# A graph network on one core: the head weights' high/low split on GpSimd, and a narrower wait for the first key projection

## What was changed

GpSimd makes the splits of all heads but the first: in the heads it waits for the first scores of head g and splits the weights of head g+1, and at a border it waits for the last product with W1. Its new loop stands behind its coefficient loop. VectorE keeps the split of the very first head. The first key piece at a border waits for its own four `y_lo` tiles; the wait for eight now stands before the second.

```diff
@@ -308,6 +308,16 @@
         assert NLN % 4 == 0
 
 
+        def split_weights(eng, g, m, name, per):
+
+            eng.wait_ge(s[name], per * (g + 1))
+            eng.sem_inc(s["gate"], 1)
+            eng.tensor_copy(w_hi[:, m], wqkv[:, m]).then_inc(s["w_hi"], 1)
+            eng.wait_ge(s["w_hi"], 2 * g + 1 + m.start // 2)
+            eng.sem_inc(s["gate"], 1)
+            eng.tensor_tensor(w_lo[:, m], wqkv[:, m], w_hi[:, m].bitcast(F32), ALU.subtract
+                              ).then_inc(s["w_split"], 1)
+
         def ln_base(i):
             return NT + NLN * i
 
@@ -546,6 +556,22 @@
                                    ).then_inc(s["coef_done"], 1)
                 pool.wait_ge(s["coef_done"], m + 1)
 
+
+            def split_head(g):
+                split_weights(pool, g, slice(0, 2), "wqk_in", 64)
+                pool.wait_ge(s["v_ready"], 3 * g + 1)
+                pool.sem_inc(s["gate"], 1)
+                split_weights(pool, g, slice(2, 3), "wv_in", 32)
+
+            with pool.Fori(0, NB) as i:
+                with pool.Fori(0, NH - 1) as h:
+                    pool.wait_ge(s["qk"], NT * (i * NH + h) + 1)
+                    pool.sem_inc(s["gate"], 1)
+                    split_head(i * NH + h + 1)
+                with pool.If(i < NB - 1):
+                    pool.wait_ge(s["w1_ps"], NP * (i + 1))
+                    pool.sem_inc(s["gate"], 1)
+                    split_head(i * NH + NH)
 
             pool.wait_ge(s["x1_out"], 16 * NT)
             pool.wait_ge(s["lnT_ready"], ln_base(NB))
@@ -997,9 +1023,10 @@
                             scale_bias("D", st["D"], 4)
                         if st.get("E") == NT - 2:
                             pe.wait_ge(s["w_split"], 2 * NH * (i + 1) + 1)
-                            pe.wait_ge(s["y_low"], NT * (i + 1) + YCHUNKS[1][0] + YCHUNKS[1][1])
+                            pe.wait_ge(s["y_low"], NT * (i + 1) + YCHUNKS[0][1])
                             kq_piece(0, 0)
                             pe.wait_ge(s["x_added"], NLN * (i + 1))
+                            pe.wait_ge(s["y_low"], NT * (i + 1) + YCHUNKS[1][0] + YCHUNKS[1][1])
                             kq_piece(0, 1)
                         if st.get("E") == NT - 1:
                             kq_piece(1, 0)
@@ -1226,20 +1253,6 @@
                 dve.tensor_tensor(y_lo(t), ps_tt[bk][:, 0:KC * P].rearrange("p (k c) -> p k c", k=KC)[:, :, 0:TR],
                                   yT_hi[:, :, t * TR:(t + 1) * TR].bitcast(F32), ALU.subtract).then_inc(s["y_low"], 1)
 
-            def split_weights(g, m, name, per):
-
-                dve.wait_ge(s[name], per * (g + 1))
-                dve.tensor_copy(w_hi[:, m], wqkv[:, m]).then_inc(s["w_hi"], 1)
-                dve.wait_ge(s["w_hi"], 2 * g + 1 + m.start // 2)
-                dve.tensor_tensor(w_lo[:, m], wqkv[:, m], w_hi[:, m].bitcast(F32), ALU.subtract
-                                  ).then_inc(s["w_split"], 1)
-
-            def split_qk(g):
-                split_weights(g, slice(0, 2), "wqk_in", 64)
-
-            def split_v(g):
-                split_weights(g, slice(2, 3), "wv_in", 32)
-
             def around_blocks(t):
 
                 ch2 = Chain(dve, s["dve_fin"], 3 * t)
@@ -1254,8 +1267,8 @@
                 dve.wait_ge(s["x1_ready"], t + 1)
 
             dve.wait_ge(s["wo_in"], 16)
-            split_qk(0)
-            split_v(0)
+            split_weights(dve, 0, slice(0, 2), "wqk_in", 64)
+            split_weights(dve, 0, slice(2, 3), "wv_in", 32)
             dve.wait_ge(s["x_in"], 16)
             for n in range(NT):
                 if n >= 4:
@@ -1281,10 +1294,6 @@
 
                 def head(g, h, last):
                     for a in range(NT + 3):
-                        if a == 3 and not last:
-                            split_qk(g + 1)
-                        if a == 5 and not last:
-                            split_v(g + 1)
                         if a == NT + 2 and not last:
                             kq_low(g + 1, 0)
                             kq_low(g + 1, 1)
@@ -1342,10 +1351,6 @@
                                         dve.wait_ge(s["x_out%d" % (j % 4)],
                                                     16 * (len(range(j % 4, NT, 4)) * (i + 1) + j // 4 + 1))
                                 y_low(nb + n, t, (n + NT) % 2)
-                                if t == NT - 4:
-                                    dve.wait_ge(s["w1_ps"], NP * (i + 1))
-                                    split_qk(i * NH + NH)
-                                    split_v(i * NH + NH)
                             with dve.If(i > NB - 2):
                                 dve.wait_ge(s["y_low"], NT * (i + 1) + t)
                                 dve.sem_inc(s["y_low"], 1)
```

## The program it belongs to

```python
for i in range(NUM_BLOCKS):                       # 4
    y = _cond_layer_norm(x, cond, s1_w[i], ...)
    q = (y @ wq + bq).reshape(N, H, Dh) * Dh ** (-0.5)     # H = 4, Dh = 128
    k = (y @ wk + bk).reshape(N, H, Dh); v = (y @ wv + bv).reshape(N, H, Dh)
    scores = einsum('ehd,ehd->eh', q[src], k[dst])         # softmax over a node's edges
    y = segment_sum(attn[:, :, None] * v[dst], src, N).reshape(N, D) @ wo + bo
    x = x + y
    x = x + relu(_cond_layer_norm(x, cond, s2_w[i], ...) @ m_w1[i] + m_b1[i]) @ m_w2[i] + m_b2[i]
x = layernorm(x0 + x)
msg = einsum('rb,bio->rio', w_comp, bases) applied per edge type, times edge_weight1
return layernorm(x + segment_sum(msg, dst, N) + h_bias)
```

## Where the time went without the edit

| | |
|---|---|
| median of 3 runs | 2579.53 us |
| profiled execution, its span | 2578.26 us, 2576.5 us |
| busy: TensorE, VectorE, ScalarE, GpSimd | 91%, 48%, 29%, 17% |
| TensorE's matmuls idle for `y_lo` of VectorE | 22.4 us in 4 waits, the longest 7.0 |
| first border: start of the first key piece, start of the transpose behind the second (24 matmuls) | 765.20 us, 772.75 us |
| last product with W1 before that border ends | 743.0 us |
| 12 projection matmuls inside head 0 (starts 397.06 to 399.80) | 2.74 us |

### Profiler output for the unedited kernel

The page is one execution under the profiler, slowest core; times in us unless marked ns, Lnnn a source line. Parts: engine busy times, 40 slices in busy tenths (PEclk is TensorE's granted clock), DMA queues, the critical chain, the costliest instruction groups (busy, mean ns, idle before and its releaser), DMA issues. The chain is left out here.

```text
span 2576.5 us, 37883 instructions
## 1 busy us (share of the span) xinstructions
PE 2332.8 (91%) x12852; PEld 1800.0 (70%) x12853; DVE 1229.6 (48%) x2584; ACT 737.1 (29%) x1025; POOL 426.7 (17%) x494
## 2 busy tenths in 40 slices
PE   1877599999989999998999999899999959999998
PEld 0667388887658888755888876588886546666664
DVE  7877833334554333454443346444434544445442
ACT  0121144444114444311544431244443120010000
POOL 5555561000000000000000000000000035444440
PEclk9988699999999999999999999999999989999999
DMA  1211010003000000300000030000015144434441
GB/s 24 86 28 33 2 16 13 12 0 111 17 25 14 12 12 7 105 21 21 14 12 12 21 91 21 22 13 12 12 41 173 42 130 138 122 114 133 116 127 41
DMA packets 84558, 126.73 MB, mean 49 GB/s; under 512 B 20233, under 2 KB 45867, under 8 KB 84249
## 3 DMA queue, kind: packets, MB, share of 16 engines
q1 hardware_dynamic: 63033, 71.78, 9.3%
q0 software_dynamic: 21376, 53.14, 7.8%
HBM read 109.10 MB, written 18.08 MB: 49 GB/s over the span
## 5 line engine op out<-in xcount | busy, mean ns | idle before, releaser
L751 PE MATMUL ps<-hbuf 128*125 128x125 bf16 (+2 forms) x5200 | 718.7, 294 | 70.6 <-DVE hbuf L1172 31.6
L751 PEld LDWEIGHTS ps<-hbuf 128*125 128x125 bf16 (+2 forms) x5200 | 637.2, 178 | 182.7 <-issue 83.6
L1297 DVE CUSTOM_DVE_ANT_0 hbuf<-ps,arena 125x1250 f32<-125x1250 f32 x160 | 233.5, 1459 | 338.6 <-PE ps L751 338.6
L654 ACT ACTIVATE hbuf<-hbuf,small 125x1250 f32<-125x1250 f32 x160 | 214.2, 1339 | 347.2 <-DVE small L1302 347.2
L558 POOL CAST idx<-ed 128x5 int32 x40 | 7.8, 196 | 1712.2 <-DMA x_dram<-xs 1699.1
L751 PE MATMUL ps<-y_hi,w_hi 128*128 128x500 f32 (+1 forms) x576 | 214.0, 372 | 23.0 <-DVE y_lo L1226 22.4
L564 POOL DMA_INDIRECT hbuf<-x_dram,idx x200 | 193.5, 967 | 216.5 <-PE ps L751 178.4
L666 ACT ACTIVATE hbuf<-ps 125x1250 f32<-125x1250 f32 x160 | 194.6, 1216 | 45.3 <-PE ps L921 44.4
L751 PE MATMUL ps<-y_hi,w_lo 128*128 128x500 f32 (+1 forms) x576 | 206.0, 358 | 0.0
L751 PE MATMUL ps<-y_lo,w_hi 128*128 128x500 f32 (+1 forms) x576 | 205.9, 358 | 0.0
L921 PEld LDWEIGHTS ps<-ident,hbuf 125*125 125x125 f32 x1600 | 196.9, 188 | 6.7
(11 more groups left out here) (180 smaller groups left out, 2733.8 us busy)
## 6 DMA issues: line engine op xcount, KB each, us to landing
xs<-x_dram SPq DMA_DIRECT2D x4, 2500.0 KB
x_dram<-xs SPq DMA_DIRECT2D x40, 250.0 KB
w<-in_L_gnn_m_w SPq DMA_DIRECT2D x8, 1024.0 KB, 6.6
arena<-in_L_gnn_bases SPq DMA_DIRECT2D x8, 1024.0 KB, 13.5
hbuf<-in_L_gnn_wq SPq DMA_DIRECT2D x16, 256.0 KB
hbuf<-in_L_gnn_wk SPq DMA_DIRECT2D x16, 256.0 KB
hbuf<-in_L_gnn_wv SPq DMA_DIRECT2D x16, 256.0 KB
w<-in_L_gnn_wo SPq DMA_DIRECT2D x4, 1024.0 KB
```

The lines of the kernel that those rows point to most:

```text
L654: act.activation(S[0:TR, t % 2], S[0:TR, t % 2], ACT.Exp, bias=nmx[:, t:t + 1], scale=SCALE, accum_out=den[:, t:t + 1]).then_inc(s["exped" ...
L751: return pe.matmul(o_, l_, r_, start=start, stop=stop)
L1297: dve.tensor_tensor_reduce(out=S[0:TR, t % 2], in0=ps_s[0:TR, 0:N], in1=Lb[:, t, :], scale=1.0, scalar=-3.0e38, op0=ALU.add, op1=ALU.max, ...
```

## Forecast, written ahead of the run

The prediction took TensorE, 91% busy, to bound the kernel. It summed 22.5 us saved at the borders less 5.5 us at the second head to 17 us saved, predicting 2563 us, range 2555 to 2573.

## Measured

New time over old: 0.997, so close to no change.

The changed kernel takes 2570.86 us (median of 10 runs, 2567.39 to 2575.35) against 2578.52 us for the kernel before (10 runs, 2576.6 to 2580.55): 7.7 us less, a ratio of 0.997 with a 95% interval of 0.996 to 0.9979. The profiled execution took 2567.84 us, its span 2566.0 us.

A forecast was written before the change was run, and what follows sets the result against it.

The forecast's parts named there:

- the direction: Whole kernel: the change makes it faster, chance 0.90, against 0.05 within 0.2% and 0.05 slower.
- The border itself: At each block border: first key piece starts right after the transposes, second when the eighth y_lo tile arrives; 7.6 us saved.
- the sum of 17 us saved: Whole kernel: 22.5 us gained at the borders less 5.5 us lost at the second head.
- the term of 22.5 us at the borders: Three block borders: 7.6 us saved at each, 22.5 us in all, or about 17 if the slow pitch stays.
- The term of 5.5 us for the second head: Head 1's key projection: GpSimd's late split stalls TensorE 4.3 us, plus 1 to 2 us if it restarts slowly.
- The other side that was feared: Heads: GpSimd's work holds up VectorE's score pass, twelve heads lose about 2.2 us each, near 2590 us; slower had chance 0.05.

## Afterwards

### Why the direction and the wait at the borders were foretold right, and the size was not

**What the outcome is made of.** The change saves 7.7 us because TensorE's wait for `y_lo` tiles at the three block borders fell from 7.0 to 1.6 us each, and because no slow run of matmuls follows that wait any more; the borders give 18.0 us. The second head takes 7.7 to 7.8 us of that away, since GpSimd can only split its weights when its coefficient loop is over, and the stretch from the last head's first scores to the end takes 1.8 to 3.3 us. (The changed kernel's two traces are also 0.3 and 1.8 us shorter ahead of the first scores, where the change moves no work.) That the late split is the largest single loss is shown by a run in which GpSimd breaks off its loop after 18 of 21 iterations to do that split: the step is gone and the kernel takes 2564.3 us, against 2570.1 for the changed kernel on the same chip. The narrower wait alone, with every split left on VectorE, takes 2570.3 us. So the move to GpSimd earns about 6 us beside the narrower wait, and pays the same at the second head.

**The border itself: right.** Foretold was a first key piece right behind the transposes, a second one when the eighth tile arrives, and 7.6 us less per border. Between the two groups of transposes around the first border's pieces the traces show 15.21 us before and 7.77 after. Both halves are needed: with the split on GpSimd but the first piece waiting for eight tiles again, that stretch is 12.06 us (13.26 at the third border), and with the narrower wait alone 12.05.

**The step that failed: the sum of 17 us saved, and in it first the term of 22.5 us at the borders.** It multiplied the 7.6 us by three (22.8; it was set down as 22.5) and took TensorE to run at full pitch around them; measured were 18.0. It holds for the second and third border (7.1 and 7.0 us in both traces), not for the first, which gave 3.9. There the granted clock is lower in two pieces of work where it had been full: 0.83 from 742 to 752 us, where the last product with W1 takes 8.71 us instead of 7.03 after the same wait of 1.9 us (before, it lay from 736 to 743 us, at 1.00), and 0.72 from 784 to 790 us, at the first scores (1.40 us for the first three matmuls, 0.83 before). That product starts at 742.25 us, 6.25 us later in the run than before, mostly by the stall of the second head. The second trace of the changed kernel repeats both places. Most of what the sum missed lies at the borders and the end and not in the late split, for which it had set down 5.5 us: with GpSimd's loop broken off early, and so nothing to pay at the second head, the kernel saves 13.7 us and not 22.5. The end was not in the sum at all: in the last block the final product with W1 takes 9.95 us, before 8.57, after a wait of 3.8 us in both:

```profile
2051.81 9.95 PE L777 MATMUL ps<-hbuf,w 128*128 128x250 f32 x32 [3.78 <-ACT hbuf L631]
```

The Trainium skill's page "TensorE: Matmul & The Clock Gate" (Part 1, "What's actually happening") says that the gate judges activity on a time base that runs free of the kernel. By that rule a slow stretch may leave one wait and turn up at another when the work shifts in time; the traces agree, with 7.03 and 8.71 us for one product after waits of 1.87 and 1.88 us, though the two traces of the changed kernel have their slow stretches at the same places.

One more trace bears on it. With the narrower wait alone, nothing is changed ahead of this product; it started 2.6 us earlier than in the kernel before, and took 8.71 us as well:

```profile
733.42 8.71 PE L751 MATMUL ps<-hbuf,w 128*128 128x250 f32 x32 [1.87 <-ACT hbuf L605]
```

So neither GpSimd's split nor the stall of the second head is needed for it. In the eight traces it took 7.03 us where it started at 736.0 to 737.6 us (three traces) and 8.71 us where it started at 733.4 or at 742.3 to 747.1 us (five). That speaks for its place in time, but a run that shifts the work and does nothing else was not made, so what sets the slow stretches stays open.

**The term of 5.5 us for the second head: mis-sized.** Foretold were a stall of 4.3 us and 1 to 2 us of slow restart; measured were 4.9 us of delay and 2.7 us of slow pitch, 7.7 together. GpSimd's copy and subtraction were sized well, 1.04 and 2.34 us where 0.9 and 2.2 were taken from longer rows. The Trainium skill's "GPSIMD Engine Reference" (section 3.1, "Elementwise — side-by-side cycle accounting") gives a two-input addition on GpSimd 1.96 times VectorE's time; the trace agrees nearly, with 2.34 us against 1.22 to 1.23 for this subtraction, 1.9 times. The slow restart is what was put too low. What was missed besides is that the stall hangs on when the loop ends, which differs from run to run: 4.7 and 5.0 us in two traces of the changed kernel, 5.1 and 10.3 us in two of the kernel with the split on GpSimd alone, whose times are 2583 to 2593 us. With the loop cut, the five times lie within 2.4 us of each other; ten of the changed kernel on the same chip are spread over 9.

**The other side that was feared: not seen.** GpSimd's work beside VectorE's score pass was feared to cost 2.2 us in each of twelve heads. That price set a whole head's work of GpSimd against VectorE's idle time in one step of the head; over a head of the kernel before, VectorE is busy 28.8 of 74 us. The score pass takes 1459 ns in the mean before and 1460 after, and the heads behind the second keep their step within 0.1 us.

### What to carry to other kernels

Before work moves to an idle engine, look for the one time that it is not idle: a split that is ready 46 us early for the third head (431.1 against 477.1 us) cost 7.7 us for the second, where its engine was still in a loop, and cutting that loop for it raised the gain from 7.9 to 13.7 us. Measure the halves of a change one by one; here the cheap half, a wait split in two, measured 2570.3 us alone and the whole change 2570.1. Where a wait of several microseconds is taken out, count its slow restart as saved only where the trace after shows the granted clock full in the stretches around it as well.

### What was not expected of the hardware

- A slow stretch of TensorE need not shrink with the wait that it follows. With the split on GpSimd, the loop cut, and the first key piece waiting for eight tiles as before, each border's wait fell from 7.0 to 4.3 us, and yet the second and third borders gained only 0.2 and 0.1 us. The stretch between their transposes still took 13.2 us (15.1 before, 11.9 at the first border), and the first scores behind it ran slow: a row of the second border shows their first three matmuls, at 1.41 us instead of 0.83.

```profile
1223.43 1.41 PE L789 MATMUL ps<-qk_lo,qk_hi 128*125 128x512 f32 x3 [2.75 <-DVE qk_lo L1296]
```

- The same GpSimd loop of indirect loads, whose first multiplication starts at 97.4 to 97.9 us, ended at 395.3, 397.2, 396.7 and 401.2 us in four traces of kernels that share its code. Work queued behind it inherits that spread.
